# Both head groups' scores of a chunk in one TensorE block, and two masks of 1024 elements per chunk

**Profile.** One profiled execution on the slowest core, in us unless ns is written; L12 is line 12 of the kernel. 1 busy time (PEld: TensorE's weight loads), 2 busy tenths in 40 slices (PEclk: granted clock), 3 DMA queues, 4 the chain that ended last, 5 costly groups with the idle time before them and its releaser, 6 DMA issues.

```text
span 1140.8 us, 21869 instructions
## 1 busy us (share of the span) xinstructions
PE 1125.3 (99%) x7975; PEld 651.4 (57%) x7975; DVE 782.3 (69%) x1494; ACT 426.0 (37%) x793; POOL 205.6 (18%) x461
## 2 busy tenths in 40 slices
PE   8899999999999999999999999999999999999998
PEld 4456556565565655656565565655656556565554
DVE  6767677676776667677676776767767677666752
ACT  6741614316143251523516134171431614326131
POOL 2411202021030210302103021120212203021011
PEclk9999999999999999999999999999999999999999
DMA  5101101010010100101001010110101001010010
GB/s 168 33 20 35 40 14 41 18 46 28 19 36 23 51 18 23 51 5 51 18 24 50 13 42 18 32 41 14 41 18 42 32 14 41 23 46 5 9 28 19
DMA packets 62302, 36.84 MB, mean 32 GB/s; under 512 B 38864, under 2 KB 58192, under 8 KB 62288
## 3 DMA queue, kind: packets, MB, share of 16 engines
q1 hardware_dynamic: 62288, 36.66, 11.4%
HBM read 19.86 MB, written 8.39 MB: 25 GB/s over the span
## 4 chain that ended last, share of the span: by engine, by line
PE 91%; issue 5%; POOL 2%; DVE 2%; ACT 0%; DMA 0%; POOLq 0%; DVEq 0%; ACTq 0%
PE ffn_ps L465 38%; PE ffn_ps L481 9%; PE s_ps L374 7%; PE att_ps L427 5%; PE att_ps L438 4%; PE ffn_ps L449 4%; PE s_ps L449 4%; PE att_ps L344 4%; PE att_ps L325 4%; PE s_ps L334 4%; PE att_ps L421 2%; PE att_ps L401 2%; PE s_ps L355 1%; PE att_ps L384 1%; PE att_ps L383 1%
## 5 line engine op out<-in xcount | busy, mean ns | idle before, releaser
L465 PE MATMUL ffn_ps<-h,w 128*128 128x512 f16 x2048 | 482.9, 380 | 0.0
L465 PEld LDWEIGHTS ffn_ps<-h,w 128*128 128x128 f16 x2048 | 188.2, 98 | 238.9 <-issue 46.9
L915 DVE SCALAR_TENSOR_TENSOR h<-ffn_ps,h 128x512 f16<-128x512 f32 x192 | 129.6, 688 | 185.0 <-ACT h L705 185.0
L705 ACT ACTIVATE h<-ffn_ps 128x512 f16<-128x512 f32 x192 | 111.0, 595 | 363.4 <-PE ffn_ps L465 362.7
L860 DVE TENSOR_TENSOR s_sb<-s_ps,causal 128x512 f32<-128x512 f32 x240 | 158.1, 685 | 26.6 <-PE s_ps L374 23.9
L1087 POOL TENSOR_TENSOR rs<-mv,consts 128x1 f32<-128x1 f32 x64 | 12.4, 194 | 625.7 <-DVE mv L886 625.7
L867 DVE RECIPROCAL den<-den 128x256 f32<-128x256 f32 x64 | 111.7, 1745 | 7.2 <-ACT den L677 7.2
L481 PE MATMUL ffn_ps<-w,h 128*128 128x256 f16 x1024 | 116.2, 273 | 0.0
L481 PEld LDWEIGHTS ffn_ps<-w,h 128*128 128x128 f16 x1024 | 98.9, 98 | 16.7 <-DVE y L924 3.3
L687 ACT ACTIVATE x1p<-x 128x256 f16<-128x256 f32 x64 | 26.6, 416 | 203.2 <-DVE x L900 203.2
L374 PE MATMUL s_ps<-q_par,kf 32*128 32x256 f32 x1024 | 91.4, 426 | 1.3 <-ACT q_par L654 0.9
(11 more groups left out here) (88 smaller groups left out, 1283.2 us busy)
## 6 DMA issues: line engine op xcount, KB each, us to landing
xt_sb<-x_t_dram SPq DMA_DIRECT2D x32, 256.0 KB, 2.8
x_sb<-x_dram SPq DMA_DIRECT2D x64, 128.0 KB, 2.0
out_dram<-y SPq DMA_DIRECT2D x64, 128.0 KB, 1.7
h<-k_dram SPq DMA_DIRECT2D x1, 1024.0 KB, 9.0
x1t<-x1p SPq DMA_TRANSPOSE x64, 2.6
h<-k_dram SPq DMA_DIRECT2D x1, 512.0 KB, 5.4
wk<-wk_t_dram SPq DMA_DIRECT2D x2, 128.0 KB, 2.4
wq<-wq_t_dram SPq DMA_DIRECT2D x1, 256.0 KB, 5.0
```

Source lines behind the costliest of these rows:

```text
L465: mm = pe.matmul(ps[:], w1[:, d, m * P:(m + 1) * P], h1[:, h, d, :], start=(d == 0 and h == 0), stop=(d == FT - 1 and h == 1))
L705: act.activation(to[:, 0, m, :], of, ACT.Relu).then_inc(high_ready.sem, 1)
L915: dve.scalar_tensor_tensor(out=to[:, 1, m, :], in0=of, scalar=0.0, in1=to[:, 0, m, :], op0=ALU.max, op1=ALU.subtract).then_inc(low_ready.s ...
```

**Old kernel.**

| what | before |
|---|---|
| time, median of 3 runs | 1143.4 us (1142.68 to 1144.12) |
| the profiled execution's own time, its span | 1142.6 us, 1140.8 us |
| TensorE matmul busy | 1125.3 us, 99% |
| VectorE / ScalarE / GpSimd busy | 69% / 37% / 18% |
| scores matmuls, L374 | x1024, mean 426 ns |
| masks, L860, 128x512 | x240, mean 685 ns |
| high half of a hidden tile, ScalarE L705 | x192, mean 595 ns |
| high half of x1, ScalarE L687 | x64, mean 416 ns |
| low half of x1, VectorE L906 (loop steps) | mean 410 ns |
| all TensorE waits for VectorE, ScalarE, GpSimd and DMA listed | 10.1 us |

**Computes.**

```
qf, kf = softplus(x Wq) + 1e-6, softplus(x Wk) + 1e-6;  v = x Wv
num_t = qf_t . sum_{s<=t} kf_s v_s ;  den_t = qf_t . sum_{s<=t} kf_s + 1e-6
x = layernorm(x + (num/den) Wo)
h = relu(s0*[x,-x] K0)*2;  h = relu(s1*h K1)*2;  x = layernorm(x + s2*h K2)
```

**Patch.** In the loop, `scores` now makes the scores of both groups at once: group 0 in the left half of each of the four banks, group 1 in the right half. One mask covers two banks, 1024 elements per partition, and so both groups of two strips. s_sb is laid out strip first. VectorE's order in the chunk loop changes with it. The opening keeps its scores by group and gets a semaphore of its own (open_full).

```diff
-        s_sb = sb("s_sb", [P, 2, G, PAIRS, 2, P])
+        s_sb = sb("s_sb", [P, 2, PAIRS, G, 2, P])
-        s_full = tally("s_full", G * C)
-        s_done = tally("s_done", 4 * C)
+        s_full = tally("s_full", C)
+        s_done = tally("s_done", 2 * C)
...
-            def scores(b, f, c, g):
-                n = c * G + g
-                if n > 0:
-                    pe.wait_ge(s_done.sem, s_done.at(b, 2 * n))
+            def scores(b, f, c):
+                if c > 0:
+                    pe.wait_ge(s_done.sem, s_done.at(b, 2 * c))
                 else:
                     pe.wait_ge(kt_ready.sem, kt_ready.at(b, C - 1))
                     pe.wait_ge(low_ready.sem, low_ready.at(f, FT))
-                strips(b, c, g)
-
-            def strips(b, c, g):
-                pe.wait_ge(q_split.sem, q_split.at(b, 2 * (g + 1)))
+                    pe.wait_ge(q_split.sem, q_split.at(b, 2 * G))
+                for g in range(G):
+                    mm = strips(c, g, g)
+                mm.then_inc(s_full.sem, 1)
+
+            def strips(c, g, half):
                 for a in range(PAIRS):
                     rows = slice(2 * DH * a, 2 * DH * (a + 1))
-                    mm = pe.matmul(s_ps[:, a, 0:2 * P], kf[rows, g, c * P:(c + 1) * P],
+                    mm = pe.matmul(s_ps[:, a, half * 2 * P:(half + 1) * 2 * P], kf[rows, g, c * P:(c + 1) * P],
                                    q_par[rows, g, :, c * P:(c + 1) * P], start=True, stop=True)
-                mm.then_inc(s_full.sem, 1)
+                return mm
...
+                pe.wait_ge(s_done.sem, s_done.at(b, 2 * (c + 1)))
                 for g in range(G):
-                    pe.wait_ge(s_done.sem, s_done.at(b, 4 * c + 2 * (g + 1)))
                     mm = weigh_group(c, g)
...
                 if att:
                     state(b, 2)
-                    scores(b, f, 0, 0)
+                    scores(b, f, 0)
                 hidden2(f, 3)
                 for c in range(C):
-                    if c > 0:
-                        fill(f, c, 0)
-                    if att:
-                        scores(b, f, c, 1)
-                    if c == 0:
-                        fill(f, c, 0)
+                    fill(f, c, 0)
                     fill(f, c, 1)
                     if att:
                         weigh(b, c)
                         if c < C - 1:
-                            scores(b, f, c + 1, 0)
+                            scores(b, f, c + 1)
                     fill(f, c, 2)
...
-            def mask_scores(b, c, job):
-                g, half = job // 2, job % 2
+            def mask_scores(b, c, half):
                 pairs = slice(2 * half, 2 * half + 2)
-                dve.wait_ge(s_full.sem, s_full.at(b, c * G + g + 1))
-                dve.tensor_tensor(s_sb[:, c % 2, g, pairs, :, :],
-                                  s_ps[:, pairs, 0:2 * P].rearrange("p a (h t) -> p a h t", h=2),
-                                  causal[:].unsqueeze(1).unsqueeze(1).to_broadcast([P, 2, 2, P]),
+                dve.wait_ge(s_full.sem, s_full.at(b, c + 1))
+                dve.tensor_tensor(s_sb[:, c % 2, pairs, :, :, :].rearrange("p a g h t -> p (a g h) t"),
+                                  s_ps[:, pairs, :].rearrange("p a (n t) -> p (a n) t", t=P),
+                                  causal[:].unsqueeze(1).to_broadcast([P, 2 * G * 2, P]),
                                   ALU.mult).then_inc(s_done.sem, 1)
```

VectorE's chunk loop:

```diff
                 for c in range(C):
                     if att:
-                        mask_scores(b, c, 2)
+                        divide(b, c)
+                        if c < C - 1:
+                            mask_scores(b, c + 1, 0)
                         if c > 0:
                             normalise1(b, c - 1)
-                        mask_scores(b, c, 3)
+                        if c < C - 1:
+                            mask_scores(b, c + 1, 1)
                         if c > 0:
                             low_x1(b, c - 1)
                         else:
                             invert(b, 3)
-                        divide(b, c)
-                        if c < C - 1:
-                            mask_scores(b, c + 1, 0)
-                            mask_scores(b, c + 1, 1)
                     low(f, 1, 4 + c)
                     if att:
                         norm1(b, c)
```

More of the change, by code:

```diff
@@ L167, in layer_kernel @@
         w0_ready, w12_ready = sem("w0_ready"), sem("w12_ready")
+        open_full = sem("open_full")
         open_masked, open_kept, open_cut = sem("open_masked"), sem("open_kept"), sem("open_cut")
@@ L306, in hidden1_bank @@
                 elif m < 4:
-                    pe.wait_ge(s_done.sem, s_done.at(f, 4 * C))
+                    pe.wait_ge(s_done.sem, s_done.at(f, 2 * C))
                 else:
@@ L331, in project_q @@
                 if not first:
-                    pe.wait_ge(s_done.sem, s_done.at(b - 1, 4 * C))
+                    pe.wait_ge(s_done.sem, s_done.at(b - 1, 2 * C))
                 for d in range(G):
@@ L428, in weigh_group @@
                                        vpad[:, c, g * PAIRS + a, par * 2 * DH:(par + 1) * 2 * DH],
-                                       s_sb[:, c % 2, g, a, par, :],
+                                       s_sb[:, c % 2, a, g, par, :],
                                        start=(c == 0 and g == 0 and par == 0), stop=(par == 1),
@@ L554, in opening_scores @@
                     pe.wait_ge(open_kept, n - G)
-                strips(0, c, g)
+                pe.wait_ge(q_split.sem, q_split.at(0, 2 * (g + 1)))
+                strips(c, g, 0).then_inc(open_full, 1)
             def opening_weigh(c):
@@ L752, in keep_scores @@
             def keep_scores(c, g):
-                act.wait_ge(s_full.sem, s_full.at(0, c * G + g + 1))
-                act.activation(s_sb[:, c % 2, g, 2:4, :, :],
+                act.wait_ge(open_full, c * G + g + 1)
+                act.activation(s_sb[:, c % 2, 2:4, g, :, :],
                                s_ps[:, 2:4, 0:2 * P].rearrange("p a (h t) -> p a h t", h=2),
@@ L818, in _ @@
             act.sem_inc(ln2_sum.sem, C)
-            act.sem_inc(s_done.sem, 4 * C)
+            act.sem_inc(s_full.sem, C)
+            act.sem_inc(s_done.sem, 2 * C)
             act.sem_inc(z_high_ready.sem, G)
@@ L972, in opening_mask @@
                 pairs = slice(2 * half, 2 * half + 2)
-                dve.wait_ge(s_full.sem, s_full.at(0, c * G + g + 1))
-                dve.tensor_tensor(s_sb[:, c % 2, g, pairs, :, :],
+                dve.wait_ge(open_full, c * G + g + 1)
+                dve.tensor_tensor(s_sb[:, c % 2, pairs, g, :, :],
                                   s_ps[:, pairs, 0:2 * P].rearrange("p a (h t) -> p a h t", h=2),
@@ L1120, in cut_scores @@
                 pool.wait_ge(open_kept, (c - 1) * G + g + 1)
-                kept = s_sb[:, c % 2, g, 2:4, :, :]
+                kept = s_sb[:, c % 2, 2:4, g, :, :]
                 pool.tensor_tensor(kept, kept, causal[:].unsqueeze(1).unsqueeze(1).to_broadcast([P, 2, 2, P]),
```

**Outcome.** Run time went down by 1.3%.

The changed kernel takes 1128.6 us (1128.13 to 1128.63), where the kernel before took 1143.32 us beside it: a ratio of 0.9873, 95% interval 0.9861 to 0.9885. It is 14.7 us, 1.3%, faster.

The account below looks back on a forecast made before the run. The prediction took TensorE, busy for 99% of the span, to bound the steady loop. From 1143.4 us it took off 20 us and added 6 us: 1129.4 us, say 1130, range 1122 to 1139.

Parts of the forecast that it names:

- the gain: TensorE, each chunk: scores of both groups back to back save one entry and one exit, 0.33 us, 20 us in all.
- the tail: Last chunk of each step: work moved behind the divide delays layer norm 2's first residual sum, 0.4 us per step, 6 us.
- TensorE's own sequence sets the time: Steady loop: TensorE is busy for 99% of the span and almost nothing makes it wait, so its sequence's length counts.
- entering and draining: Scores block on TensorE: 0.22 us of its 0.65 us, beside two rounds of passes taking 0.43 us.
- strongest way to slower: Second group's strips don't stream, only 6.6 us goes; step ends cost 1.3 us each: 1156 us; slower had chance 0.06.
- the masks are off the path: VectorE: four masks of 0.69 us become two of about 1.2 us, ending about 1.8 us before the weighing.

**Why the prediction came out: the gain was right, the tail was oversized.**

The main cause of the result: making the scores of both head groups back to back takes one entry into and one exit from the four-strip working of TensorE (four matmuls of 32 rows side by side in its array) out of each of 60 chunks. A chunk shrank from 7.27 to 6.95 us, 19.2 us in all. With two full-array matmul passes put between the groups and all else of the change kept, the chunk took 7.27 us again and the kernel 1147.07 us instead of 1128.6 us.

The forecast was 1130 us, 1122 to 1139; measured was 1128.6 us. Point by point:

- That TensorE's own sequence sets the time and waits hardly count: held. The change removed no matmul pass and the time fell by 14.7 us, with the clock unchanged.
- That a scores block holds two rounds of 0.215 us (0.43 us) and 0.22 us of entering and draining, and costs the passes behind it another 0.11 us: held. The forecast was 0.33 us per chunk; the trace shows 0.32 us. The second group streamed behind the first: the joint block takes 1.08 us, which is 0.65 + 0.43. So the strongest way to slower, in which the second group doesn't stream and the end of a step costs 1.3 us, did not occur. The Trainium skill, page "TensorEngine Tiling (Array Packing)", Key Properties, says that changing the tiling mode drains TensorE while tiles of one mode work in parallel. The traces agree with both: 0.32 us per visit beside its streaming, and full rate within it.
- That the masks are off the path: held, with 1.97 us to spare where about 1.8 us was reckoned. With four narrow masks in place of two wide ones the time was the same, 1127.7 us, a ratio of 0.9874 against 0.9873. Their size was off, though: four masks of 0.69 us made into two of 1.2 us promised 0.18 us saved per wide mask, but two narrow ones back to back overlap and take 1.28 to 1.29 us against 1.22 us, 0.07 us saved.
- That in the last chunk the work moved behind the divide (the normalise and the high x1 of the chunk before) holds up the last high and low half of the hidden values and so layer norm 2's first residual sum, and that TensorE waits for this sum: the mechanism held, the size did not. This is the term that was mis-sized, 0.40 us per step (6 us) where the trace shows 0.29 us (4.4 us). The delay was worked out by adding whole durations end to end: 0.42 + 0.47 + 0.42 + 0.60 = 1.91 us from the divide to the last low half. In the trace of the changed kernel it is 1.79 us (589.23 - 587.44): the normalise starts 0.34 us after a divide that lasts 0.42, and the last high half 0.33 us after a high x1 that lasts 0.42. In these rows instructions that follow each other on one engine without waiting overlap by 0.08 to 0.09 us; with the two hand-overs between the engines, 0.03 us each, that is 0.17 - 0.06 = 0.11 us, the part by which the term was too large.

Two runs show the tail by itself. With the two groups' strips apart again but VectorE's new order kept, the kernel was 4.4 us slower than before the change (1147.07 against 1142.67 us beside it). With the scores joint and the last chunk's order altered, so that the last high half comes ahead of the high x1 and the low x1 comes after the statistics, it took 1125.66 us, and TensorE's wait for that sum fell from 0.51 to 0.31 us per step. It was 0.22 us before the change; the other 0.09 us stays, as the moved low x1 meets GpSimd's statistics, whose first instruction takes 0.28 us instead of 0.19.

The sum was 20 us gained less 6 us lost, 14 us; the traces give 19.2 less 4.4, 14.8 us, and the measured times 14.7 us. Both terms were too large, so part of the closeness of the sum is luck: their errors, 0.8 and 1.6 us, work against each other.

**What to carry to other kernels.**

When TensorE is the bound, price a block of small tiles by what it holds its neighbours up, from start to start, and not by its matmuls' durations: here a visit held TensorE for 0.75 us (0.64 us of its own and 0.11 us in the passes beside it) and 0.32 us of that was entering and leaving, and joining two visits saved it at no cost in work. When a joint block forces a new order on the other engines, follow the last iteration separately: work that hid in every other chunk stood ahead of a just-in-time sum there, and gave back 4.4 of 19.2 us. Add up such a chain from start-to-start distances in the trace, since whole durations count the overlap between neighbours twice.

**What the runs showed of the hardware.**

- Entering four-strip work from full-array w1 passes and leaving it costs 0.32 us of TensorE's time beside the streaming (7.27 - 6.95 us per chunk), and as much when only two passes lie between two visits.
- A further round of four 32-row strips, two passes of 256 float32 columns each, costs 0.43 us (1.08 - 0.65 us), the time in which two full-array passes of 256 float32 columns stream (2 x 0.215 us).
- VectorE's second mask of a pair costs about 0.60 us and not 0.69 (1.28 to 1.29 us for two).
- In the trace with the last chunk's order altered, GpSimd's first instruction of a layer norm's statistics, on one element per partition, took 0.28 us at each of the 33 places where VectorE's low x1, with two SBUF inputs, was running as it started, and 0.19 us elsewhere, also beside a VectorE instruction with one SBUF and one PSUM input. In one of them it started at 591.15 and ended at 591.43, just behind VectorE's low x1, which ran from 590.99 to 591.38. The Trainium skill, page "SBUF — State Buffer", section "SBUF: two separate sides", says that a VectorE instruction with two SBUF inputs and a GpSimd one that reads SBUF exclude each other on a shared pair of ports. The ends, 0.05 us apart at all 33 places, agree with that; no run tested it by itself.
